# Edge attention with residual norm: the last stage's constants, first rows and sums gathers moved ahead

## The diff under test

The last stage's constants (chunk masks, indices, negative identity, centring matrix) are made at the head of the edges stage by GpSimd and VectorE, in buffers that live on. The first rows of the tiles are loaded by the sync engine's queue in the edge loop's last bodies and behind it, instead of by ScalarE's queue between the loads of the flags. Their transposes stand at the start of the last stage, the chain sums in body 1 instead of 4, the way back in bodies 1 and 2 instead of 4 and 5. All 49 gathers of sums stand ahead of the log-sum gathers; the sums of the last 13 blocks go into the buffer of the first rows.

```diff
+CB = P // CHUNKS
+CODE_SETS = -(-BLOCKS // CB)
+FIRSTS_AT = 385
+ZG = 1
...
+        def sb_late(name, shape, dt=f32):
+            return ctx.enter_context(nc.sbuf_tensor(name, shape, dt, side="right"))
+
+        late = dict(firsts=sb_late("firsts", [P, KT, AW]), ends=sb_late("ends", [P, 3]), oc=sb_late("in_chunk", [P, BLOCKS, CHUNKS]),
+                    ocx=sb_late("in_chunk_spans", [P, CODE_SETS * P]), idx=sb_late("lse_rows", [P, BLOCKS], i32), nident=sb_late("neg_ident", [P, P]),
+                    same_c=sb_late("same_chunk", [P, CB, CHUNKS]), same_b=sb_late("same_head", [P, CB, H]), cen=sb_late("centring", [P, 2, H, D]),
+                    s_first=nc.alloc_semaphore(name="firsts_loaded"))
...
+    spare = z[:].rearrange("p r t k d -> p (r t k d)")
+    ge = spare[:, 0:BLOCKS * (CHUNKS + 1)].rearrange("p (b c) -> p b c", c=CHUNKS + 1)
+    at_i = BLOCKS * (CHUNKS + 1)
+    nc_, thr, p_f = spare[:, at_i:at_i + BLOCKS], spare[:, at_i + 64:at_i + 64 + CHUNKS + 1], spare[:, at_i + 96:at_i + 98]
+    thr_i, p_i = spare[:, at_i + 128:at_i + 128 + CHUNKS + 1].bitcast(i32), spare[:, at_i + 160:at_i + 163].bitcast(i32)
+    c_i = spare[:, at_i + 192:at_i + 192 + P].bitcast(i32).rearrange("p (b c) -> p b c", c=CHUNKS)
+    b_i = spare[:, at_i + 320:at_i + 320 + CB * H].bitcast(i32).rearrange("p (b h) -> p b h", h=H)
+    firsts, ends, oc, same_c, same_b, cen = t["firsts"], t["ends"], t["oc"], t["same_c"], t["same_b"], t["cen"]
+    ocx = t["ocx"][:].rearrange("p (b c) -> p b c", c=CHUNKS)
+    s_k, s_ch, s_pad = sem("chunk_numbers"), sem("edges_dve_chain"), sem("firsts_padded")
+    assert CB == H and PEEL + UNROLL * ((GROUPS - 1 - PEEL) // UNROLL) <= FIRSTS_AT
...
+            def load_firsts(kk):
+
+                g0, g1 = kk * SET_G, min((kk + 1) * SET_G, GROUPS)
+                sp.dma_start(firsts[0:(g1 - g0) * TILES, kk, :], first_rows[g0:g1, 0, :, :]).then_inc(t["s_first"], 16)
...
+                kk = c - FIRSTS_AT
+                if not loop and (0 <= kk < KT - 2 or c == (KT - 1) * SET_G + STORE_LAG + 1):
+                    kk = min(kk, KT - 2)
+                    if kk in (0, KT - 2):
+                        for k in range(AG):
+                            sp.wait_ge(s_sst[k], 16 * len(range(k, (kk + 1 if kk else KT - 2) * SET_G, AG)))
+                    load_firsts(kk)
...
+            sp.wait_ge(s_pad, 1)
+            load_firsts(KT - 1)
...
+            g.iota(thr_i, pattern=[[CE, CHUNKS + 1]], base=0, channel_multiplier=0).then_inc(s_k, 1)
+            g.iota(p_i[:, 0:1], pattern=[[0, 1]], base=0, channel_multiplier=1).then_inc(s_k, 1)
+            g.iota(c_i, pattern=[[0, CB], [1, CHUNKS]], base=0, channel_multiplier=0).then_inc(s_k, 1)
+            g.iota(b_i, pattern=[[1, CB], [0, H]], base=0, channel_multiplier=0).then_inc(s_k, 1)
+            g.memset(ocx[:, BLOCKS:, :], 0.0).then_inc(s_k, 1)
+            g.memset(firsts[:, KT - 1, :], 0.0).then_inc(s_pad, 1)
...
+            dve.wait_ge(s_k, 5)
+            link(v.tensor_tensor(out=ends[:, 1:2], in0=t["ends_f"][:, 1:2], in1=t["ends_f"][:, 0:1], op=ALU.not_equal))
+            link(v.tensor_scalar(out=ends[:, 1:2], in0=ends[:, 1:2], scalar1=-BIG, scalar2=None, op0=ALU.mult))
+            link(v.tensor_copy(out=thr, in_=thr_i))
...
+            link(v.tensor_tensor(out=cen[:, 1, :, :], in0=cen[:, 0, :, :], in1=t["rows16"][:, ZG, :].unsqueeze(1).to_broadcast([P, H, D]), op=ALU.mult))
...
-    NBK, EARLY, XBR = 4, 4, 9
+    NBK, XBR, KEPT = 4, 9, 36
...
-    sums = sb("t_sums", [P, BLOCKS, AW])
+    sums = sb("t_sums", [P, KEPT, AW])
     flat = sums[:].rearrange("p b c -> p (b c)")
     xt_t, st_t = flat[:, 0:2 * HALF], flat[:, 2 * HALF:4 * HALF]
-    firsts = flat[:, 4 * HALF:6 * HALF].rearrange("p (k c) -> p k c", c=AW)
+    firsts, ends, oc, idx, nident, same_c, same_b, cen = (t[k] for k in ("firsts", "ends", "oc", "idx", "nident", "same_c", "same_b", "cen"))
     back = firsts
-    more = flat[:, 6 * HALF:7 * HALF]
+    more = flat[:, 4 * HALF:5 * HALF]
...
+    def sums_of(n):
+
+        b = NBK * n
+        return sums[:, b:b + NBK, :] if b < KEPT else firsts[:, b - KEPT:min(b - KEPT + NBK, KT), :]
...
-            g.memset(firsts[:, KT - 1, :], 0.0).then_inc(s_k2, 1)
-            g.iota(thr_i[:], pattern=[[CE, CHUNKS + 1]], base=0, channel_multiplier=0).then_inc(s_k, 1)
-            g.iota(p_i[:, 0:1], pattern=[[0, 1]], base=0, channel_multiplier=1).then_inc(s_k, 1)
-            g.iota(c_i[:], pattern=[[0, CB], [1, CHUNKS]], base=0, channel_multiplier=0).then_inc(s_k, 1)
-            g.iota(b_i[:], pattern=[[1, CB], [0, H]], base=0, channel_multiplier=0).then_inc(s_k, 1)
-            g.memset(ocx[:, BLOCKS:, :], 0.0).then_inc(s_k, 1)
-            g.memset(m[:, 0:1], -BIG).then_inc(s_k, 1)
...
             def gather_sums(n):
                 if turn(n):
                     for b in range(NBK * n, NBK * n + turn(n)[0]):
-                        g.indirect_dma_start(out=sums[:, b, :], out_offset=None, in_=t["sums_d"],
+                        g.indirect_dma_start(out=sums_of(n)[:, b - NBK * n, :], out_offset=None, in_=t["sums_d"],
                                              in_offset=bass.IndirectOffsetOnAxis(ap=t["sum_idx"][:, b:b + 1].bitcast(u32), axis=0),
                                              bounds_check=last_sum, oob_is_err=True).then_inc(s_sg, 16)
 
-            for n in range(EARLY):
+            for n in range(TURNS):
                 gather_sums(n)
             pool.wait_ge(s_biasc, 2)
...
-                gather_sums(n + EARLY)
...
-            dve.wait_ge(s_k, 6)
-            link(v.tensor_tensor(out=ends[:, 1:2], in0=t["ends_f"][:, 1:2], in1=t["ends_f"][:, 0:1], op=ALU.not_equal))
-            link(v.tensor_scalar(out=ends[:, 1:2], in0=ends[:, 1:2], scalar1=-BIG, scalar2=None, op0=ALU.mult))
-            link(v.tensor_copy(out=thr[:], in_=thr_i[:]))
-            link(v.tensor_tensor(out=ge, in0=t["end_pos"][:].unsqueeze(2).to_broadcast([P, BLOCKS, CHUNKS + 1]),
-                                 in1=thr[:].unsqueeze(1).to_broadcast([P, BLOCKS, CHUNKS + 1]), op=ALU.is_ge))
-            link(v.tensor_tensor(out=oc[:], in0=ge[:, :, 0:CHUNKS], in1=ge[:, :, 1:CHUNKS + 1], op=ALU.subtract))
-            link(v.tensor_reduce(out=nc_[:], in_=ge[:, :, 1:CHUNKS + 1], axis=AX.X, op=ALU.add))
-            link(v.scalar_tensor_tensor(out=nc_[:], in0=nc_[:], scalar=-float(CE), in1=t["end_pos"][:], op0=ALU.mult, op1=ALU.add))
-            link(v.tensor_copy(out=idx[:], in_=nc_[:]))
-            link(v.tensor_tensor(out=ge[:, :, 0:CHUNKS], in0=t["first_pos"][:, 0:BLOCKS].unsqueeze(2).to_broadcast([P, BLOCKS, CHUNKS]),
-                                 in1=thr[:, 0:CHUNKS].unsqueeze(1).to_broadcast([P, BLOCKS, CHUNKS]), op=ALU.is_lt))
-            link(v.tensor_tensor(out=ocx[:, 0:BLOCKS, 1:CHUNKS], in0=oc[:, :, 1:CHUNKS], in1=ge[:, :, 1:CHUNKS], op=ALU.mult))
-            link(v.tensor_reduce(out=nc_[:], in_=ocx[:, 0:BLOCKS, 1:CHUNKS], axis=AX.X, op=ALU.add))
-            link(v.tensor_scalar(out=ocx[:, 0:BLOCKS, 0], in0=nc_[:], scalar1=-1.0, scalar2=1.0, op0=ALU.mult, op1=ALU.add))
-            v.tensor_scalar(out=nident[:], in0=ident[:], scalar1=-1.0, scalar2=None, op0=ALU.mult).then_inc(s_oc, 1)
-            link(v.tensor_scalar(out=p_i[:, 1:2], in0=p_i[:, 0:1], scalar1=CHUNKS - 1, scalar2=None, op0=ALU.bitwise_and))
-            link(v.tensor_scalar(out=p_i[:, 2:3], in0=p_i[:, 0:1], scalar1=4, scalar2=None, op0=ALU.arith_shift_right))
-            link(v.tensor_copy(out=p_f[:], in_=p_i[:, 1:3]))
-            link(v.tensor_copy(out=same_c[:], in_=c_i[:]))
-            link(v.tensor_copy(out=same_b[:], in_=b_i[:]))
-            link(v.tensor_scalar(out=same_c[:], in0=same_c[:], scalar1=p_f[:, 0:1], scalar2=None, op0=ALU.is_equal))
-            link(v.tensor_scalar(out=same_b[:], in0=same_b[:], scalar1=p_f[:, 1:2], scalar2=None, op0=ALU.is_equal))
-            link(v.scalar_tensor_tensor(out=cen[:, 0, :, :], in0=same_b[:, :, 0:1].to_broadcast([P, H, D]), scalar=-1.0 / D,
-                                        in1=ident[:].rearrange("p (h d) -> p h d", d=D), op0=ALU.mult, op1=ALU.add))
-            v.tensor_tensor(out=cen[:, 1, :, :], in0=cen[:, 0, :, :], in1=rows16[:, ZG, :].unsqueeze(1).to_broadcast([P, H, D]), op=ALU.mult).then_inc(s_cen, 1)
+            link(v.memset(m[:, 0:1], -BIG))
...
-                if k == 4:
+                if k == 1:
                     dve.wait_ge(s_cc, SETS)
-                    dve.wait_ge(s_ci, 16 * (KT + 1))
+                    dve.wait_ge(s_more, 16)
...
-                if k == 0:
-                    act.wait_ge(s_k2, 1)
-                    first_rows = t["sums_d"][0:GROUPS * GE, :].rearrange("(g r j) c -> g r j c", r=P, j=TILES)
-                    for kk in range(KT):
-                        g0, g1 = kk * P // TILES, min((kk + 1) * P // TILES, GROUPS)
-                        act.dma_start(firsts[0:(g1 - g0) * TILES, kk, :], first_rows[g0:g1, 0, :, :]).then_inc(s_ci, 16)
```

(120 more changed lines are left out.)

## The program it belongs to

```python
q, k, v = (layer_norm(einsum('nf,hfd->hnd', x_node, W), g, b) for each of Wq, Wk, Wv)
ke, ve = (layer_norm(einsum('ef,hfd->hed', x_edge, W), g, b) for each of Wke, Wve)
rel_k = layer_norm(concatenate([ke, k[:, src]], -1) @ relk_W + relk_b, relk_g, relk_beta)
qk = sum(q[:, dst] * rel_k, -1) / 4.0
m = segment_max(qk.T, dst); se = segment_sum(exp(qk.T - m[dst]), dst)
lse = log(se) + m
rel_v = layer_norm(concatenate([ve, v[:, src]], -1) @ relv_W + relv_b, relv_g, relv_beta)
h = (qk - lse.T[:, dst]) * rel_v
agg = segment_sum(h, dst)
z = layer_norm(relu(agg @ z_W + z_b), z_g, z_beta)
out = layernorm(x + z.reshape(N, -1))
```

## Where the time went without the edit

| what | before |
|---|---|
| time, median of 3 runs | 3216.49 us (3212.87 to 3217.0) |
| the profiled execution: time, span | 3212.21 us, 3210.4 us |
| busy over the span | PE 90%, DVE 94%, ACT 73%, POOL 77% |
| the edges stage starts; first indirect gather; first DVE product with gathered rows | 196.6; 200.0; 215.3 us |
| last stage's first instructions | 2889.24 us |
| DVE's last scan of the 14 bodies' loop (L1612) | 3013.07 us, 2.08 us long |
| DVE busy in 2955 to 3020 us | 59.30 of 65.00 us |
| PE's first transpose of turns 8, 9, 10, 11 (L2043) | 3149.41, 3160.33, 3170.25, 3179.75 us |
| gap between the starts of GpSimd's gathers once the turns run (3046.17, 3047.49, 3048.81) | 1.32 us |
| one cycle of a body: exponent-sum scan, maximum scan, two passes (DVE) | 2.08, 2.06, 1.09, 1.09 us |

### Its profile

How to read it: one execution, slowest core, us unless ns; L and a number is a source line. 1 busy time by engine, 2 the same in 40 slices (tenths; PEclk the granted TensorE clock), 3 DMA queues, 4 the chain that set the end, 5 groups by cost and what they waited for, 6 DMA issues and landing times. The chain is left out here.

```text
span 3210.4 us, 75024 instructions
## 1 busy us (share of the span) xinstructions
PE 2895.1 (90%) x18870; PEld 2505.8 (78%) x18870; DVE 3004.6 (94%) x4142; ACT 2333.1 (73%) x5276; POOL 2472.7 (77%) x1854
## 2 busy tenths in 40 slices
PE   5669999999999999999999999999999999975744
PEld 3348888888888888888888888888888888863522
DVE  7869999999999999999999999999999999987645
ACT  2447887888888887888877887888788887763425
POOL 6678888888888888888888888888888888851772
PEclk8889999999999999999999999999999999997967
DMA  4568888888888888888888888888888888855531
GB/s 91 159 177 240 249 249 250 248 246 250 250 248 245 249 250 251 247 247 248 251 248 247 248 249 248 249 247 250 251 248 247 248 249 249 247 181 174 143 85 52
DMA packets 660640, 722.70 MB, mean 225 GB/s; under 512 B 97969, under 2 KB 554278, under 8 KB 659933
## 3 DMA queue, kind: packets, MB, share of 16 engines
q1 hardware_dynamic: 566294, 504.24, 49.3%
q0 software_dynamic: 84896, 211.67, 25.1%
q10 hardware_dynamic: 9383, 6.03, 0.8%
HBM read 482.87 MB, written 237.97 MB: 225 GB/s over the span
## 5 line engine op out<-in xcount | busy, mean ns | idle before, releaser
L1257 POOL DMA_INDIRECT e_rows<-node_table,e_gcol x1564 | 2179.7, 1394 | 485.6 <-issue 476.6
L1085 PE MATMUL banks<-w_edge,e_eat 128*128 128x240 f32 x6256 | 1399.3, 367 | 3.3 <-DVE e_p L1327 2.6
L1085 PEld LDWEIGHTS banks<-w_edge,e_eat 128*128 128x128 f32 x6256 | 1180.0, 190 | 115.3 <-DVE e_p L1327 11.4
L1078 PE MATMUL banks<-e_h,e_oh 128*128 128x256 f32 x3128 | 826.2, 387 | 8.1 <-ACT e_agg L1163 4.2
L1310 DVE TENSOR_REDUCE e_zs<-e_z 128x96 f32<-128x1440 f32 x391 | 646.2, 1653 | 0.2
L1078 PEld LDWEIGHTS banks<-e_h,e_oh 128*128 128x128 f32 x3128 | 533.5, 190 | 52.2 <-DVE e_h L1335 5.1
L1163 ACT ACTIVATE e_agg<-banks 128x512 f32<-128x512 f32 x782 | 465.2, 595 | 104.2 <-PE banks L1078 103.9
L1345 DVE TENSOR_REDUCE e_yvar<-e_ysq 128x64 f32<-128x960 f32 x391 | 448.2, 1146 | 11.0 <-ACT e_ysq L1193 11.0
L1327 DVE TENSOR_TENSOR e_p<-banks,e_yr 128x960 f32<-128x960 f32 x391 | 449.0, 1148 | 3.3 <-PE banks L1085 3.3
L1335 DVE TENSOR_TENSOR e_h<-e_p,e_zw 128x960 f32<-128x960 f32 x391 | 449.3, 1149 | 0.1
L1275 DVE TENSOR_TENSOR e_p<-e_p,e_rows 128x960 f32<-128x960 f32 x391 | 449.2, 1149 | 0.0
(11 more groups left out here) (409 smaller groups left out, 2610.3 us busy)
## 6 DMA issues: line engine op xcount, KB each, us to landing
tile_sums<-e_agg SPq DMA_DIRECT2D x391, 512.0 KB
e_q<-q_by_rank SPq DMA_DIRECT2D x1564, 96.0 KB
e_ea<-in_edge_attr SPq DMA_DIRECT2D x390, 256.0 KB
e_rows<-node_table,e_gcol POOLq DMA_INDIRECT x1564
edge_lse<-t_lse_sb SPq DMA_DIRECT2D x14, 448.0 KB, 4.5
edge_qk<-e_qkt SPq DMA_DIRECT2D x130, 48.0 KB
node_table<-n_tb SPq DMA_DIRECT2D x24, 240.0 KB, 2.4
t_x<-edge_qk SPq DMA_DIRECT2D x2, 2240.0 KB
```

The lines of the kernel that those rows point to most:

```text
L1078: last = nc.tensor.matmul(agg_ps[:, (j % 2) * AW:(j % 2 + 1) * AW], oh[:, x % OR, j, :], hh[:, x % HR, j, :, :, :].rearrange("p h s d -> p ...
L1085: last = nc.tensor.matmul(out_ps[:, j // 2, (j % 2) * 2 * HC:(j % 2 + 1) * 2 * HC], eat[:, x % 4, j * P:(j + 1) * P], t["w_edge"][:, at:at ...
L1257: g.indirect_dma_start(out=rows[:, k, j, :], out_offset=None, in_=table, in_offset=bass.IndirectOffsetOnAxis(ap=gcol[:, kb, at:at + 1].bit ...
```

## On the chip

Run time stayed within half a per cent, up by 0.38%.

The changed kernel took 3228.78 us (median of 9 runs, 3222.89 to 3230.57) against 3215.74 us (median of 9 runs) of the kernel before: a ratio of 1.0038 with a 95% interval of 1.0027 to 1.0048. It is slower, where faster was forecast. The profiled execution took 3226.49 us, with a span of 3224.7 us. The granted clock is the same, 0.963 before and 0.959 after, and busy time is too: 3004.6 us of DVE before, 3004.3 after.

The account below looks back on a forecast made before the run. The prediction counted only the last 320 us, with GpSimd's path keeping the bodies' earlier end from being used and the turns gaining. Sum: 3216.5 - 16 + 3 + 1, about 3204 us, range 3187 to 3212.

Parts of the forecast that it names:

- 1 us, 2 to 3 us and 16 us less: Whole kernel: head of edge loop 1 us later, first log-sum gather 2 to 3 us later, turns 16 us shorter.
- chain sums already done: Last stage, VectorE: chain sums finished before body 2 begins near 2912 us, instead of about 2929.
- adds from 2914 us: Last stage, GpSimd: adding DMAs can start near 2914 instead of 2956.85 us, and need 33.6 us as before.
- body 2 near 2912 us instead of 2929: Last stage, VectorE: without first-row loads before the flags and ten microseconds of constants, body 2 begins that much earlier.
- GpSimd's path: Last stage: adds from 2914, 49 gathers to 3031, 11 us of bias additions, first log-sum gather near 3042 against 3039.58.
- the bodies' early end: Last stage: bodies and log-sum stores end about 24 us earlier, near 3013, but GpSimd keeps the stage from using that.
- The other way that the prediction named: Last stage: gathers beside scans slow to over 3 us each, GpSimd 25 us late, 3225 us; slower had chance 0.04.
- The turns: End of last stage: four gathers a turn instead of eight shorten the periods, 16 us off in all.
- 4 us in each of the first two or three turns: Turns: 4 us or so saved in each while the pipeline fills, besides about 1.2 us over six full turns.
- At the head: Edge loop's head: ten microseconds of VectorE work fit before its first product at 215.3 us; 1 us allowed.

## Looking back

### Why the prediction was wrong

The prediction was 3204 us, faster by 12; the changed kernel took 3228.78 us, slower by 13. The main cause is one load: the flags of the tile chains (`tile_chains`), which the change put behind all flag loads on ScalarE's queue while it moved their use forward. They held the start of GpSimd's adding DMAs until 58.3 us into the last stage, where the forecast had 25 and the kernel before 67.6. GpSimd's gathers of sums, 49 instead of 16, stand behind those adds and ahead of the log-sum gathers, and took 83.5 us, where the kernel before spent 38.0 us, so that a start 9.3 us sooner could not pay for them. With this load alone issued earlier the kernel took 3208.9 us.

In the profiles the last stage began 4.6 us later than before, its first log-sum gather came 33.5 us later in the stage, and the turns (the last part of the stage, four blocks of 128 nodes each) took 23.8 us less: together the 14.3 us by which the two spans differ. The forecast had 1 us, 2 to 3 us and 16 us less.

**The step that failed: "chain sums already done" by 2912 us, adds from 2914 us.** The prediction counted the first-row loads that left ScalarE's queue and did not ask when the other input of the chain sums, the flags of the chains, would land. The change had put that load behind all four loads of the edge flags and its use at body 1 instead of 4 (a body is a step of VectorE's scans over 896 edges in each lane). It landed 46.4 us after its issue; VectorE stood 24.93 us, and the adding DMAs started at 2952.12 us, 38 us after the forecast. Issued right behind the first part of the flags, the same load landed in 10.7 us, and the kernel took 3208.9 us, 0.2% under the kernel before (ratio 0.9980, 0.9968 to 0.9992) and inside the range that the prediction gave. This one line is the difference between a faster and a slower kernel: 1.0038 against 0.9980, some 19 us, of which the two profiles show 12.5. The Trainium skill's page "DMA: Bandwidth & Descriptors", section "Queues, rings and completion order", says that ScalarE owns one row of rings and that each DMA engine consumes descriptors in ring order; the 46.4 us behind 3136 KB of flags and the 10.7 us behind 224 KB agree with it.

**The same bandwidth is still to be paid.** The flags, the logits and the chains kept the DMA engines 99% busy from 2895 to 2920 us in the changed kernel. There body 1 waited 9.67 us for its logits and began 19.8 us after the stage's start, 13.4 us sooner than before, of the 17 us that the forecast (body 2 near 2912 us instead of 2929) had counted on. With the chain load early it waited 19.40 us for its flags and began 29.1 us after the stage's start, only 4 us sooner than the 33.2 us of the kernel before: what one load gains in this stretch another loses. The adds then started 42.6 us into the stage, still 18 us later than the forecast had them. A part of that is a term that the prediction left out: the chain sums, now between body 1 and body 2, take 7.1 us on VectorE, and from their start to the first add it is 9.2 us in both kernels.

**GpSimd's path was sized rightly from a wrong start.** From the first adding DMA to the first log-sum gather the prediction had 128 us, and it took 125.6 (2952.12 to 3077.69). The prediction saw that the bodies' early end would be worth little to GpSimd. With the chain sums put back at body 4 in the changed kernel the bodies ended 17.5 us sooner in the stage, the adds began no sooner (58.1 us into it), and the stage was 7.0 us shorter, because 14 instead of 22 of the gathers ran beside VectorE's scans, some 2.1 us apart, and the others mostly at 1.32 us (ratio 1.0014 against 1.0038). The other way that the prediction named, gathers slowed to over 3 us each and a time of 3225 us, is near the measured time by luck: the gathers stayed 2.10 us apart.

**The turns gave back more than forecast**, 23.8 us and not 16 (170.8 to 147.0 us from the first log-sum gather to the end). The forecast had 4 us in each of the first two or three turns and some 7 over the later ones. In the changed kernel VectorE took up the log-sums of the first turns 5.2 to 5.8 us apart (3084.26, 3089.45, 3095.25, 3100.48, 3106.27 us), some 5 us under the period of before each: four such steps, 20.6 us together. The later turns, 9.3 to 11.1 us apart with VectorE waiting some 3.5 us in each for ScalarE, gave only the other 3.2 us.

**Moving the gathers ahead gained nothing.** In the kernel before, alone, it costs 0.38% (3226.5 us, ratio 1.0038, 1.0022 to 1.0054): GpSimd's adds start 65 us into the last stage there, it had only 5.16 us of waiting ahead of the log-sums to fill with 33 more DMAs, they push those back by 33.8 us, and the turns return 23.6. In the changed kernel undoing it changes nothing (ratio 1.0040 against 1.0038), since the bodies, held up by the chain load, end late as well, and GpSimd then waits 25.11 us for what follows them. With the chain load early, undoing it changes nothing either (0.9978 against 0.9980): the log-sum gathers start 24.9 us sooner and the turns take 21.9 us longer. The log-sum gathers wait for the later of two paths, the bodies' and GpSimd's, and in the changed kernel the late chain load lies on both; that is why putting this one load right is enough and undoing the gathers is not.

**At the head** the forecast allowed 1 us for the ten microseconds of constants on VectorE, and they cost nothing that shows. VectorE's first product with gathered rows came 2.4 us later (217.69 against 215.29 us), but the edges stage itself had begun 3.1 us later, before any of the constants; counted from its start the product came 0.7 us sooner. In the five profiles of kernels with the changed first two stages it began at 198.9 to 202.6 us, in the three others at 196.2 to 198.0. Giving the kernel before the changed kernel's addresses in the first two stages did not move its time (ratio 0.9997). What makes these 3.1 us is open; they are a part of the 14.3 us by which the two profiled spans differ.

### What to carry to other kernels

When a change brings a consumer forward, list all its inputs, and for each the queue that it is in and what stands before it; the same late load kept VectorE waiting 2.88 us when it was needed at step 4 and 24.93 us when it was needed at step 1. Moving work on an engine ahead of a join helps only if the engine is idle there: count what idle time is left there before the join, and compare the two paths, since undoing the fault of one shows nothing while the other is as late.

### What the runs showed of the hardware that was not expected

The indirect DMAs that GpSimd starts were 2.10 us apart in the changed kernel while VectorE worked on the bodies (22 of them from 2983.04 to 3029.31 us) and mostly 1.32 us apart afterwards; that is known from the trace of before, and the new runs agree. New is its size for the plan: the same 49 gathers took 83.5 us, and 76.8 us when, with the chain sums back at body 4, the bodies ended 17.5 us sooner in the stage. The Trainium skill's "GPSIMD Engine Reference", section "1. Specifications", says that GpSimd shares its SBUF interfaces with VectorE and names instructions with two SBUF inputs among those that contend; the rows fit that, but no run here took such instructions away alone.

From 2920 to 2940 us the DMA engines were only 56% busy in the changed kernel, at 167 GB/s, while VectorE stood for the load of the chains; from 2895 to 2920 us they were 99% busy at 276 GB/s. These two stretches, from the view of time windows (microseconds, then the engines' busy time, clock, DMA share and GB/s):

```profile
2895.00:2920.00 25.00, 15.01 (x48) 9.77 (x48) 8.48 (x6) 6.83 (x13) 0.00 (x0) 0.64 0.99 276
2920.00:2940.00 20.00, 1.50 (x3) 0.34 (x2) 0.00 (x0) 1.75 (x2) 0.00 (x0) 0.59 0.56 167
```

What was left of the loads of flags, logits and chains at the end did not fill the engines. Why was not tried.
